# Five of the last fifteen pair sums of a graph network's expert layer moved to GpSimd

## The chip, the cores and the metric

The kernel runs on one core of one Trainium2 chip. The metric is device time in microseconds (us) of one execution, from runs of the whole program; the change touches only its last stage, some 260 us of 5900. All data is float32 but for a few tables.

## What is computed

The program is a graph network layer followed by a mixture of four experts, for 12500 nodes of 256 features. Cut to what the change touches:

```python
x = x + gnn(layernorm(x), src, dst, edge_weight)
# ffn: per node, scores of 4 experts from a graph attention (GAT) over 131072 edges
scores = layernorm(agg).reshape(M, HEADS, NUM_EXPERTS).mean(1)
topk_s, topk_i = top_k(scores, 2)
w = softmax(topk_s)
for ei in range(NUM_EXPERTS):
    g = where(topk_i == ei, w, 0).sum(-1)
    hh = gelu(x @ W1[ei] + b1[ei])
    out = out + g[..., None] * (hh @ W2[ei] + b2[ei])
return x + out
```

All four expert outputs are computed for every node, and the last stage multiplies them by the gates `g` and adds them up.

## The kernel before

The nodes lie in 98 tiles of 128, one node to a partition. Two tiles make a pair; there are 49 pairs, 0 to 48. An earlier stage has written, for each pair, the outputs of the four experts (with the residual and the bias in them) to `y_dram`: 2 tiles x 4 experts x 256 features, 1024 KB a pair. The last stage, `combine`, reads them back into sixteen slots in SBUF (`y_of(i)`, slot i modulo 16; four of the slots are `ys_ahead`, twelve are `ys`), weights them with the gates and writes 256 KB a pair to the output.

The gates are worked out on VectorE in six parts of tiles, `PART = [0, 10, 28, 48, 68, 88, 98]`, so part 4 holds pairs 34 to 43 and part 5 holds pairs 44 to 48. For each part `gates(part)` (lines 1770 to 1825) is a chain of some thirty small operations, each waiting for the one before; at three places it asks ScalarE for an exponential, a square root and another exponential (`weights`, `deviation`, `gate`), and waits for it at lines 1784, 1802 and 1821. The gates come out in `sc` (line 1825), and `s_gates` is raised. The rows of the graph attention that the gates need are gathered by GpSimd, 98 gathers at line 1679, first of all in this stage; GpSimd does nothing else in it.

A pair is summed in one of two ways. VectorE (`pair`, lines 1827 to 1843) does a `tensor_scalar` for the first expert and three `scalar_tensor_tensor` for the others, for each of the two tiles: two operations of line 1836 and six of line 1839, the latter with two inputs in SBUF. TensorE multiplies with diagonal matrices of the gates (line 1750, sixteen matmul passes a pair in the trace, summed in PSUM); ScalarE makes the eight diagonals of a pair (line 1708) and copies the sum out of PSUM (line 1714). ScalarE does the diagonals of one pair ahead of the copy of the pair before it (`summed`). VectorE has every fourth pair of parts 0 to 4 and every second of part 5, so 34, 38, 42, 44, 46 and 48 among the last fifteen; TensorE has the other nine. VectorE takes its pairs of a part right behind that part's gates, and then goes on to the next part's gates. ScalarE puts the requests of the next part's gates between the pairs of a part: the first exponential after four TensorE pairs of the part, the square root after the fifth, the last exponential after the sixth.

SyncE's queue holds both stores and loads of the pairs, in the order of their numbers (`store` and `refill`, lines 1650 to 1671): store 0, store 1, store 2, load 16, store 3, load 17 and so on. A store waits for the sum of its pair, a load for the end of the store that empties its slot, and all behind it in the queue wait too. Load 48 stands behind store 34; behind it are the stores of 35 to 48 alone.

Of the kernel before, what the change touches and what calls it, by code (L numbers as in the profile page):

```python
# [9 lines left out]
ALU = mybir.AluOpType  # L10
# [4 lines left out]
P = 128  # L15
NODES = 12500
FEAT = 256
# [33 lines left out]
HEADS, EXPERTS = 4, 4  # L51
# [3 lines left out]
PAIRS = TILES // 2  # L55
# [8 lines left out]
SLOTS = 16  # L64
# [27 lines left out]
def build(nc, x, src, dst, edge_weight, W, b, W_gat, att_src, att_dst, b_gat, gamma, beta,  # L92
# [14 lines left out]
    with ExitStack() as top:  # L107
# [61 lines left out]
        attention_and_experts(nc, sem, m)  # L169
        layers.close()  # L170
        combine(nc, sem, b_gat, gamma, beta, out, m)


# [964 lines left out]
def load_pair(eng, m, i, k, y):  # L1138

    eng.dma_start(y, m.y_dram.rearrange("(t p) e f -> p t e f", p=P)[:, 2 * i:2 * i + 2, :, :]  # L1140
                  ).then_inc(m.s_load[k], 16)
# [445 lines left out]
def combine(nc, sem, b_gat, gamma, beta, out, m):  # L1587


    with ExitStack() as ctx:  # L1590
        def sb(name, shape, dt=F32):
            return ctx.enter_context(nc.sbuf_tensor(name, shape, dt))

        T = TILES
        PART = [0, 10, 28, 48, 68, 88, T]
        PARTS = len(PART) - 1
        BY_VECTOR = [i for n in range(PARTS) for i in range(PART[n] // 2, PART[n + 1] // 2)
                     if (i - PART[n] // 2) % (4 if n < PARTS - 1 else 2) == 0]
        BY_TENSOR = [i for i in range(PAIRS) if i not in BY_VECTOR]
        SUMS, DIAGS = 4, 3  # L1600
        ns = m.ns

# [11 lines left out]
        sc = sb("sc", [P, T, EXPERTS])  # L1614
# [7 lines left out]
        s_in, s_out, in0, out0 = m.s_load, m.s_store, m.loads, m.stores  # L1622
        s_gates = sem("f_gates_ready")
        s_dg, s_mm = sem("f_diagonals"), sem("f_pair_summed")
        s_done_v, s_done_t = sem("f_vector_pair_done"), sem("f_tensor_pair_done")

        out_t = out[0:FULL_TILES * P, :].rearrange("(t p) f -> p t f", p=P)

        def y_of(i):
            k = i % SLOTS  # L1630
            return m.ys_ahead[:, k] if k < AHEAD else ys_more[:, k - AHEAD]

        def out_of(i):
            return y_of(i)[:, :, 0, :]

        def loaded(i):
            return in0[i % SLOTS] + 16 * (i // SLOTS + 1)
# [3 lines left out]
        @block.sync  # L1641
        def _(sp):
            for k in range(AHEAD, SLOTS // 2):
                load_pair(sp, m, k, k, y_of(k))
            for n, a in enumerate((b_gat, gamma, beta)):
                sp.dma_start(vec[:, n, :], a.rearrange("(o c) -> o c", o=1).to_broadcast([P, HE])).then_inc(s_c, 16)
            for k in range(SLOTS // 2, SLOTS):
                load_pair(sp, m, k, k, y_of(k))

            def store(i):  # L1650
                k = i % SLOTS
                if i in BY_VECTOR:
                    sp.wait_ge(s_done_v, BY_VECTOR.index(i) + 1)
                else:
                    sp.wait_ge(s_done_t, BY_TENSOR.index(i) + 1)
                if i == PAIRS - 1:
                    sp.dma_start(out_t[:, T - 2, :], out_of(i)[:, 0, :]).then_inc(s_out[k], 16)
                    sp.dma_start(out[FULL_TILES * P:NODES, :], out_of(i)[0:LAST_ROWS, 1, :]).then_inc(s_out[k], 16)
                else:
                    sp.dma_start(out_t[:, 2 * i:2 * i + 2, :], out_of(i)).then_inc(s_out[k], 16)  # L1660

            def refill(i):
                k = i % SLOTS
                sp.wait_ge(s_out[k], out0[k] + 16 * (i // SLOTS))
                load_pair(sp, m, i, k, y_of(i))

            for i in range(PAIRS):
                store(i)
                if 0 <= i - 2 < PAIRS - SLOTS:
                    refill(i - 2 + SLOTS)  # L1670
            for k in range(SLOTS):
                sp.wait_ge(s_out[k], out0[k] + 16 * (len(range(k, PAIRS, SLOTS)) + (k == (PAIRS - 1) % SLOTS)))

        @block.gpsimd
        def _(pool):

            for part in range(PARTS):
                for t in range(PART[part], PART[part + 1]):
                    pool.indirect_dma_start(ns[:, t, :], None, m.state_dram,  # L1679
                                            bass.IndirectOffsetOnAxis(ap=m.last_pos[:, t:t + 1], axis=0)  # L1680
                                            ).then_inc(s_got[part], 16)

        @block.scalar
        def _(act):
# [17 lines left out]
            def diagonals(j):  # L1702
                tile = 2 * BY_TENSOR[j]
                if j >= DIAGS:
                    act.wait_ge(s_mm, j - DIAGS + 1)
                for t in range(2):
                    for e in range(EXPERTS):
                        q = act.activation(diag[:, j % DIAGS, t, e, :], m.ident[:], ACT.Identity,
                                           scale=sc[:, tile + t, e:e + 1])
                q.then_inc(s_dg, 1)  # L1710

            def out_of_psum(j):
                act.wait_ge(s_mm, j + 1)
                act.copy(out_of(BY_TENSOR[j]), psum[j % SUMS][:]).then_inc(s_done_t, 1)  # L1714

            def summed(n, start, stop):

                first = sum(i < PART[n] // 2 for i in BY_TENSOR)
                count = sum(i < PART[n + 1] // 2 for i in BY_TENSOR) - first
                if start == 0:  # L1720
                    act.wait_ge(s_gates, n + 1)
                for j in range(first + start, first + min(stop, count)):
                    diagonals(j)
                    if j > 0:
                        out_of_psum(j - 1)
# [12 lines left out]
            summed(PARTS - 1, 0, PAIRS)  # L1738
            out_of_psum(len(BY_TENSOR) - 1)

# [14 lines left out]
        def _(v):  # L1755
# [89 lines left out]
            for part in range(PARTS):  # L1845
                gates(part)
                v.sem_inc(s_gates, 1)
                for i in BY_VECTOR:
                    if PART[part] <= 2 * i < PART[part + 1]:
# [24 lines left out]
```

## Time and profile before

| | us |
|---|---|
| median of three runs | 5917.44 (5915.16 to 5923.17) |
| the execution in the profile | 5904.09 |
| its span, first to last instruction | 5902.1 |
| last gather of this stage on GpSimd ends | 5767.3 |
| last copy of a sum out of PSUM ends | 5898.96 |

Over the whole span TensorE is busy 58%, VectorE 35%, ScalarE 14% and GpSimd 46%. These shares belong mostly to earlier stages. The last stage begins near 5643 us; from about 5785 to 5890 the DMA engines are full, with some 410 GB/s. A page of the profile names engines PE (TensorE), PEld (its weight load), DVE (VectorE), ACT (ScalarE), POOL (GpSimd) and SP (SyncE); L1750 is line 1750 of the kernel.

### The profile page before, as it was taken

To read this page: it belongs to the slowest core of one execution; us is meant where nothing else is said; L and a number is where in the kernel's file an instruction comes from. 1 tells how busy PE (TensorE), PEld (TensorE's weight loads), DVE (VectorE), ACT (ScalarE), POOL (GpSimd) and SP (SyncE) were. 2 spreads that over 40 slices of the span, in tenths; PEclk is the share of its full clock that TensorE was granted. 3 is DMA by queue.
4 is the path that set the end of the run, shared out by engine and by line. 5 is a ranking of instruction groups with operands and counts; after the bars stand their busy time and mean duration, and the time that the engine had idled before them with its cause. 6 is when DMAs were issued, how large, how long until landed. Compare 5 with 4: busy or idle time off the path is not lost. (4 is left out here: it accounts for less than half of the span.)

```text
span 5902.1 us, 60303 instructions
## 1 busy us (share of the span) xinstructions
PE 3412.9 (58%) x13893; PEld 2606.7 (44%) x13894; DVE 2051.9 (35%) x6854; ACT 819.5 (14%) x2321; POOL 2720.3 (46%) x2817
## 2 busy tenths in 40 slices
PE   1455554555656666777622227955729285479917
PEld 0334343444444444555511016843618174368816
DVE  5554454444544545453200001321303022134336
ACT  3200000000001111111200001211102021122216
POOL 4566664555554445555477771053351705320050
PEclk6677687777777777889755558976859587689968
DMA  7533332222222222333111111121111111111138
GB/s 225 158 91 89 90 92 72 80 78 81 82 78 76 76 81 83 87 94 96 29 24 10 13 11 34 47 67 24 46 15 58 12 39 37 26 46 57 47 124 311
DMA packets 276744, 425.82 MB, mean 72 GB/s; under 512 B 59304, under 2 KB 210355, under 8 KB 275507
## 3 DMA queue, kind: packets, MB, share of 16 engines
q0 software_dynamic: 114208, 217.09, 14.8%
q1 hardware_dynamic: 64319, 114.73, 5.3%
q10 hardware_dynamic: 98004, 91.50, 4.9%
q8 instruction: 93, 1.52, 0.1%
q14 instruction: 120, 0.98, 0.1%
HBM read 317.12 MB, written 105.98 MB: 72 GB/s over the span
## 5 line engine op out<-in xcount | busy, mean ns | idle before, releaser
L710 POOL DMA_INDIRECT rows<-feats,src_t x1500 | 1450.9, 967 | 1205.2 <-PE node_sums L879 626.6
L879 PE MATMUL node_sums<-rows,ys_ahead 128*128 x3904 | 1185.4, 462 | 930.2 <-issue 450.0
L1255 POOL DMA_INDIRECT got<-row_dram,src_sorted x1024 | 1008.4, 985 | 1302.9 <-DMA state_dram<-got 986.5
L879 PEld LDWEIGHTS node_sums<-rows,ys_ahead 128*128 128x128 f32 x3904 | 865.2, 231 | 1211.7 <-issue 1070.2
L1338 PE MATMUL d_hidden<-d_yt,w 128*128 128x256 f32 x3136 | 814.4, 400 | 538.7 <-issue 536.9
L1349 PE MATMUL d_expert<-w,hid 128*128 128x256 f32 x3136 | 803.8, 397 | 529.9 <-issue 529.2
L1338 PEld LDWEIGHTS d_hidden<-d_yt,w 128*128 128x128 f32 x3136 | 623.3, 200 | 688.5 <-issue 613.0
L1349 PEld LDWEIGHTS d_expert<-w,hid 128*128 128x128 f32 x3136 | 623.0, 199 | 688.0 <-issue 612.7
L1401 DVE TENSOR_TENSOR yo<-d_expert,x_and_b 128x512 f32<-128x512 f32 x196 | 135.6, 692 | 2169.6 <-remote 1186.8
L1282 ACT ACTIVATE hid<-d_hidden,b1c 128x256 f32<-128x256 f32 x784 | 324.5, 471 | 2308.8 <-remote 1135.6
L940 DVE TENSOR_SCALAR ys_ahead<-iota,rel,ew_t 128x128 f32<-128x128 f32 x1952 | 567.6, 358 | 180.7 <-issue 116.3
L1057 DVE TENSOR_SCALAR ys_ahead<-iota_b,hist_columns 128x128 bf16<-128x128 bf16 (+1 forms) x2048 | 350.2, 273 | 98.3 <-issue 95.4
L769 ACT COPY edge_plan<-node_sums 128x256 f32<-128x256 f32 x98 | 36.5, 373 | 2383.7 <-remote 1691.5
L936 DVE TENSOR_SCALAR rel<-dst_t,step_base 128x4 f32 x488 | 117.4, 241 | 685.1 <-issue 304.0
L1053 DVE CAST hist_columns<-ys_ahead 128x16 f32<-128x16 bf16 x128 | 18.0, 194 | 406.7 <-remote 255.5
L1262 POOL DMA_INDIRECT first_row<-state_dram,first_end x1 | 0.9, 946 | 331.0 <-DMA state_dram<-got 331.0
L500 POOL DMA_INDIRECT adst_first<-node_dst,first_pos x98 | 96.3, 983 | 105.0 <-DVEq L1104 67.1
L1750 PE MATMUL f_sum<-ys,gate_diagonals 128*128 128x256 f32 x384 | 92.8, 404 | 77.9 <-issue 77.9
L867 PE MATMUL x_product<-edge_plan 128*128 128x256 f32 x400 | 121.7, 433 | 3.1 <-issue 3.1
L1750 PEld LDWEIGHTS f_sum<-ys,gate_diagonals 128*128 128x128 f32 x384 | 77.0, 203 | 93.3 <-issue 81.9
L1679 POOL DMA_INDIRECT edge_plan<-state_dram,last_pos x98 | 93.7, 956 | 31.8 <-issue 29.6
L867 PEld LDWEIGHTS x_product<-edge_plan 128*128 128x128 f32 x400 | 87.8, 219 | 17.7 <-issue 2.4
(303 smaller groups left out, 2430.1 us busy)
## 6 DMA issues: line engine op xcount, KB each, us to landing
y_dram<-yo ACTq DMA_DIRECT2D x196, 256.0 KB
ys<-y_dram SPq DMA_DIRECT2D x36, 1024.0 KB
rows<-feats,src_t POOLq DMA_INDIRECT x1500
got<-row_dram,src_sorted POOLq DMA_INDIRECT x1024
ys_ahead<-y_dram SPq DMA_DIRECT2D x13, 1024.0 KB
x_dram<-edge_plan ACTq DMA_DIRECT2D x98, 128.0 KB
d_x<-x_dram ACTq DMA_DIRECT2D x49, 256.0 KB
ys_ahead<-in_x ACTq DMA_DIRECT2D x97, 128.0 KB
```

The lines of the kernel that those rows point to most:

```text
L710: pool.indirect_dma_start(rows[:, g % RING, j, :], None, feats, bass.IndirectOffsetOnAxis(ap=m.src_t[:, g * GT + j:g * GT + j + 1], axis=0 ...
L867: t = pe.matmul(psX[:, 0:FEAT], sums_t[:, k * P:(k + 1) * P], w_t[:, k, :], start=False, stop=(k == HALVES - 1))
L879: t = pe.matmul(psA[:, ds(((code >> 1) & 1) * 512, FEAT)], hot[:, r, j, :], rows[:, ds((code >> 2) & (RING - 1), 1), j, :], start=False, s ...
L936: v.tensor_scalar(rel[:, r, :], m.dst_t[:, ds(g * GT, GT)], m.step_base[:, ds(s, 1)], None, ALU.subtract).then_inc(s_rel, 1)
L940: t = v.tensor_scalar(hot[:, r, j, :], m.iota[:], rel[:, r, j:j + 1], m.ew_t[:, ds(g * GT + j, 1)], ALU.is_equal, ALU.mult)
L1057: c.inc(v.tensor_scalar(t[:, q % 2, j, :], iota_b[:, 0:wide], col[:, q % 2, n, j:j + 1], None, ALU.is_equal))
L1255: pool.indirect_dma_start(got[:, k, j, 0:ROWF], None, m.row_dram, bass.IndirectOffsetOnAxis(ap=m.src_sorted[:, BEGIN[b] + j:BEGIN[b] + j + ...
L1282: t = act.activation(hid[:, e % 2, 2 * q + f, :], psL[(e % 2) * 2 + q][:, f, :], ACT.Gelu, bias=b1c[:, e, 2 * q + f:2 * q + f + 1])
L1338: t = pe.matmul(psL[(e % 2) * 2 + q][:, f, :], w1[:, h, e, (2 * q + f) * P:(2 * q + f + 1) * P], yt[:, k, h, :], start=(h == 0), stop=(h = ...
L1349: q = pe.matmul(psO[e % 2][:, t, :], hid[:, e % 2, f, t * P:(t + 1) * P], w2[:, f, e, :], start=(f == 0), stop=(f == FB - 1))
L1401: v.tensor_tensor(yo[:, e, :, :], psO[e % 2][:], xb[:, e, :, :], ALU.add).then_inc(s_yo, 1)
L1750: q = pe.matmul(psum[j % SUMS][:, t, :], diag[:, j % DIAGS, t, e, :], y_of(i)[:, t, e, :], start=(e == 0), stop=(e == EXPERTS - 1))
```

## The change

Of the last fifteen pairs, GpSimd sums 36, 38, 40, 42 and 46. VectorE sums 34, 44 and 47, TensorE 35, 37, 39, 41, 43, 45 and 48. Pairs 0 to 33 stay as they were. GpSimd does its pairs after its gathers. For each it waits for the gates of the part and for the load, and then does three operations in place, each waiting for the one before: a multiplication of all 2 x 4 x 256 elements of a partition with the gates, a sum of experts 0 and 1 with 2 and 3 (1024 elements), and a sum of the two that are left (512). SyncE's stores of these pairs wait for the third operation.

```diff
-        BY_VECTOR = [i for n in range(PARTS) for i in range(PART[n] // 2, PART[n + 1] // 2)
-                     if (i - PART[n] // 2) % (4 if n < PARTS - 1 else 2) == 0]
-        BY_TENSOR = [i for i in range(PAIRS) if i not in BY_VECTOR]
+        BY_POOL = [36, 38, 40, 42, 46]
+        BY_VECTOR = [i for n in range(PARTS - 2) for i in range(PART[n] // 2, PART[n + 1] // 2)
+                     if (i - PART[n] // 2) % 4 == 0] + [34, 44, 47]
+        BY_TENSOR = [i for i in range(PAIRS) if i not in BY_VECTOR and i not in BY_POOL]
...
+        s_done_p = sem("f_gpsimd_sums")
...
                     sp.wait_ge(s_done_v, BY_VECTOR.index(i) + 1)
+                elif i in BY_POOL:
+                    sp.wait_ge(s_done_p, 3 * (BY_POOL.index(i) + 1))
                 else:
...
+            for i in BY_POOL:
+                pool.wait_ge(s_gates, 1 + max(n for n in range(PARTS) if PART[n] <= 2 * i))
+                pool.wait_ge(s_in[i % SLOTS], loaded(i))
+                y, n = y_of(i), 3 * BY_POOL.index(i)
+                pool.tensor_tensor(y, y, sc[:, 2 * i:2 * i + 2, :, None].to_broadcast([P, 2, EXPERTS, FEAT]), ALU.mult
+                                   ).then_inc(s_done_p, 1)
+                pool.wait_ge(s_done_p, n + 1)
+                pool.tensor_tensor(y[:, :, 0:2, :], y[:, :, 0:2, :], y[:, :, 2:4, :], ALU.add).then_inc(s_done_p, 1)
+                pool.wait_ge(s_done_p, n + 2)
+                pool.tensor_tensor(y[:, :, 0, :], y[:, :, 0, :], y[:, :, 1, :], ALU.add).then_inc(s_done_p, 1)
```

## Rows read from the trace of the kernel before

**Rows 1.** Chain of waits, its last stretch: start us, length us, engine, line.
```profile
5768.12 6.12 PE f_sum L1750 x16
...
5883.38 3.69 PE f_sum L1750 x16
...
5887.74 10.61 PE f_sum L1750 x48
...
5898.37 0.59 ACT ys L1714
```

**Rows 2.** Timeline of SyncE's queue: start, length, line, count; loads L1140, stores L1660.
```profile
5860.65 0.38 SPq L1140 DMA_DIRECT2D ys<-y_dram  x1
...
5876.95 0.56 SPq L1660 DMA_DIRECT2D out<-ys_ahead  x1
5879.69 0.38 SPq L1140 DMA_DIRECT2D ys_ahead<-y_dram  x1
...
5899.40 0.47 SPq L1657 DMA_DIRECT2D out<-ys_ahead  x1
```

**Rows 3.** Busy time by stretch, 5870 to 5880: engines, granted clock, DMA share, GB/s.
```profile
5870.00:5880.00 10.00, 10.00 (x48) 8.72 (x47) 7.19 (x23) 8.56 (x26) 0.00 (x0) 1.00 1.04 413
```

**Rows 4.** Timeline of VectorE; in brackets the idle time before and its releaser.
```profile
5859.74 0.24 DVE L1825 TENSOR_TENSOR sc<-f_ge,one 128x80 f32<-128x80 f32 x1
...
5860.92 3.09 DVE L1839 SCALAR_TENSOR_TENSOR ys_ahead<-ys_ahead,sc 128x256 f32<-128x256 f32 x6
...
5869.49 0.74 DVE L1836 TENSOR_SCALAR ys<-ys,sc 128x256 f32<-128x256 f32 x2 [1.71 <-DMA ys<-y_dram]
...
5873.27 0.19 DVE L1779 TENSOR_TENSOR f_w<-edge_plan,one 128x40 f32<-128x40 f32 x1
...
5876.08 0.33 DVE L1785 TENSOR_TENSOR num<-edge_plan,f_w 128x160 f32<-128x160 f32 x1 [2.11 <-ACT f_w L1689]
...
5876.56 0.19 DVE L1787 TENSOR_TENSOR src_sorted<-edge_plan,f_w 128x40 f32<-128x40 f32 x1
...
5881.06 0.22 DVE L1803 RECIPROCAL one<-one 128x10 f32<-128x10 f32 x1 [0.31 <-ACT one L1694]
...
5885.41 0.20 DVE L1822 TENSOR_TENSOR f_ge<-f_ge,src_sorted 128x40 f32<-128x40 f32 x1 [1.75 <-ACT f_ge L1700]
...
5886.12 0.20 DVE L1825 TENSOR_TENSOR sc<-f_ge,one 128x40 f32<-128x40 f32 x1
...
5892.81 2.46 DVE L1839 SCALAR_TENSOR_TENSOR ys_ahead<-ys_ahead,sc 128x256 f32<-128x256 f32 x6
```

**Rows 5.** Timeline of ScalarE, the first exponential of part 5's gates.
```profile
5875.77 0.27 ACT L1689 ACTIVATE f_w<-f_w 128x80 f32<-128x80 f32 x1
```

**Rows 6.** GpSimd's instructions by line and shape: count, busy us, mean ns, idle us.
```profile
L325 POOL MEMSET ones<- 128x128 f32 x1 | 0.2, 195 | 0.0
...
L737 POOL MEMSET ys_ahead<- 128x512 f32 x1 | 0.5, 525 | 0.0
...
L334 POOL TENSOR_SCALAR_AFFINE_SELECT ident<-ident 128x128 f32<-128x128 f32 x1 | 0.3, 285 | 0.0
```

**Rows 7.** Timeline of GpSimd, its last gather.
```profile
5766.36 0.94 POOL L1679 DMA_INDIRECT edge_plan<-state_dram,last_pos  x1 [0.30 <-issue]
```

**Rows 8.** Timelines of earlier stages: gathers beside VectorE operations with one or two inputs.
```profile
2859.28 1.62 DVE L1098 TENSOR_REDUCE node_row<-ys_ahead 128x352 f32<-128x1408 f32 x1
2860.42 0.97 POOL L500 DMA_INDIRECT adst_first<-node_dst,first_pos  x1 [0.30 <-issue]
...
2861.49 1.62 DVE L1102 TENSOR_TENSOR node_row<-node_row,rstd_all 128x1408 f32<-128x1408 f32 x1
2861.70 2.25 POOL L500 DMA_INDIRECT adst_first<-node_dst,first_pos  x1 [0.30 <-issue]
...
2585.96 1.22 DVE L1032 TENSOR_TENSOR seg_keep<-edge_plan 128x1023 f32<-128x1023 f32 x1
2586.06 1.94 POOL L710 DMA_INDIRECT rows<-feats,src_t  x1 [0.30 <-issue]
```

## Prediction

> **What bounds the kernel now.** I first read the chain of waits. Its last pieces are TensorE's matmuls of line 1750 and one copy by ScalarE [rows 1]: three pairs take 10.61 us, some 3.5 us each, and the last copy ends at 5898.96. Then the SyncE queue: everything after that copy is the issue of the last three stores and their landing, 3.1 us to the span's end at 5902.1 [rows 2]. The queue also tells that loads no longer bound the end: the last load (pair 48) is issued at 5879.69, behind the store of pair 34. A load takes nearly 9 us to arrive: pair 42 is issued at 5860.65 [rows 2] and VectorE, which waits for it, starts at 5869.49 [rows 4]. So pair 48 is there at about 5888.5, ten microseconds before the end. From 5870 to 5880 TensorE is 100% busy, VectorE 72%, ScalarE 86%, GpSimd 0, and the DMA engines are full [rows 3]; the bound is passing from the transfers to TensorE and its helper ScalarE. Third, VectorE: the gates of part 4 end at 5859.98, pair 34 follows, and the gates of part 5 run from 5873.27 to 5886.32. Last, ScalarE [rows 5], because VectorE waits for it inside the gates: 2.11 us for the exponentials that ScalarE starts at 5875.77, and 0.31 and 1.75 us later [rows 4].
>
> **What is removed.** TensorE loses two of its last nine pairs (36 and 40; 46 was VectorE's, 47 goes to VectorE and 48 comes to TensorE). VectorE has three pairs in place of six. The largest gain is what TensorE's chain gives up. With VectorE undisturbed, the gates of part 5 still wait for the exponentials at 5875.77, as those come after four pairs of part 4 on ScalarE before and after; the later 1.75 us fall away, since ScalarE comes sooner to its last step. Gates at 5884.6, diagonals of 45 to 5887.1, copy of 43 to 5887.7, diagonals of 48 to 5890.1, matmuls of 48 (3.7 us [rows 1]) to 5893.8, copy to 5894.4, two stores and landing 2.75: 5897.2, that is -5 us or -0.08%. No more can come of it: pair 48 isn't loaded before 5888.5.
>
> **What is added: the price of one pair on GpSimd.** Each pair is a multiplication over 2048 elements of a partition, a sum of 1024 and one of 512: 3584 elements, all with two inputs in SBUF. No row of before shows such an operation on GpSimd. The nearest are its memsets and its select [rows 6]. A memset of 128 elements takes 0.195 us and one of 512 takes 0.525: 0.86 ns for an element and 0.085 fixed. The select of 128, which also reads one input, takes 0.285: the read adds 0.09, or 0.70 ns an element. Two reads make 0.86 + 2 x 0.70 = 2.27 ns: 4.73, 2.41 and 1.25 us, together 8.4 us a pair. The lower bound is the memset's rate with all reads hidden, 3.3 us a pair; the upper is twice the select's rate, 2 x 1.56 ns, 11.5 us. I take 8.4, because two reads are nearest to a select with one read more. The Trainium skill (GPSIMD Engine Reference, § 3.1) gives 4497 ns for a two-input add of 2048 on GpSimd and advises VectorE for such work; no run here shows it. By it a pair would be some 7.9 us (an estimate), and the sum below 2.5 us shorter.
>
> **When it can start.** GpSimd's last gather ends at 5767.3 [rows 7]; the cover for five pairs is real, 135 us of an idle engine. But pair 36 needs the gates of part 4, so it begins at about 5860.2, with its load long there. The three operations wait for each other; between its gathers GpSimd loses 0.30 us [rows 7], so a free pair takes 8.4 + 2 x 0.3 = 9.0.
>
> **What it meets.** VectorE works in the same stretch, with operations of two SBUF inputs: six in pair 34 and some twenty in the gates of part 5. Does that matter? The rows of the earlier stages say so [rows 8]. A gather on GpSimd takes 0.95 us. One that starts at 2861.70, 0.21 us after a VectorE product of 1408 elements (to 2863.11), takes 2.25, longer by 1.30: about what was left of the product. One at 2586.06 beside a product to 2587.18 takes 1.94, again longer by what was left. Beside a reduction with one input (2859.28 to 2860.90) a gather takes 0.97. So a VectorE operation of two inputs keeps GpSimd out until it is over. Whether GpSimd's operation keeps VectorE out likewise can't be seen in before, since a gather touches SBUF only shortly: its price lies between nothing and the whole GpSimd operation. I take the whole operation, because rows 8 show waiting to the end of an instruction and no slow sharing. The Trainium skill (SBUF — State Buffer, § Who interferes with whom) says just that: whichever of the two starts first has the shared port for its whole instruction. The trace agrees for the half that it shows.
>
> **The sum.** Then the engines take turns: one operation of GpSimd, one of VectorE (0.5 us), so a GpSimd pair lasts 8.4 + 3 x 0.5 = 9.9. Pair 36 ends at 5870.1, pair 38 at 5880.0. In these six turns VectorE gets the six two-input operations of pair 34 (alone they take 3.09 [rows 4]): done at 5880.0 for 5863.9. That is past 5876.95, when SyncE comes to store 34 [rows 2], so the load of 48 moves some 3 us, which nobody waits for. During pair 40 the three operations of lines 1779 to 1781 pass, the third at 5889.8; ScalarE answers at 5890.2. During pair 42 lines 1785 and 1786 pass; GpSimd is done at 5899.3 and now waits for the gates itself. The rest of the gates, from line 1787, takes 9.76 in before (5876.56 to 5886.32 [rows 4]), less the 1.75 that no longer arise: 8.0, to 5907.3. Only now can pairs 44 to 48 be summed. GpSimd takes 46 from 5907.5 to 5916.9 (8.4 and two turns). VectorE gets two operations of pair 44 in the turns, the other four by 5918.6, and pair 47 by 5921.5 (0.6 for its first two operations, 2.46 for the six [rows 4]). TensorE, idle for some 25 us, may be as slow as behind its long idle stretch before 5768, 6.12 a pair [rows 1]: 48 copied by 5921.7, about the same. From there 3.1 us: 5924.6, that is 22.5 us more than 5902.1. Generally the end is 5882.6 plus five times the price of a pair. If VectorE gets two operations into each gap, pair 34 and the gates come sooner, but GpSimd later by as much: the same steps give 5922.6, so the order of the turns matters little.
>
> The execution in the profile took 5904.09 us, 2 more than its span; the runs have a median of 5917.44, 13 higher. I put the difference on the median: 5940. About 0.2% (11.8 us) is what a measurement can tell from no change.
>
> **Rivals.** (a) *Both engines run freely.* For it: no row shows VectorE held up. Against it: rows 8. Then GpSimd's own length decides: 5860.2 + 5 x 9.0 = 5905.2 for pair 46, its store and what follows 3.6: 5908.8, +7, no change that can be told. It becomes slower by 0.2% only from 9.4 us a pair. (b) *GpSimd is cheap*, under 5 us a pair, reads hidden behind writes: even with turns pair 42 is over by 5886 and TensorE's shorter chain sets the end, -5 us at best and +5 at the most. Taking turns costs over 0.2% only from 6.3 us a pair (5882.6 + 5 x 6.3 = 5914); this is the point that decides the sign of the verdict. Against: the select's 0.285. (c) *Only GpSimd waits*: rows 8 show no more than that. Each of its fifteen operations then starts up to 0.3 us later than with the gap alone, behind a VectorE operation of 0.5, and VectorE is on time: 5908.8 + 15 x 0.3 = 5913.3 at most, +11, still just no change. Against: a GpSimd operation of 4.7 us that holds nothing while it reads would be unlike the product of 1.62 us that held all. (d) *The change moves nothing*: if some other wait, such as the last load, ended the span anyhow. Against: pair 48's load is ten microseconds early.
>
> **How the numbers follow.** Taking turns at 6.3 us a pair or more: 0.60. Free engines: 0.15, of it 0.02 above 9.4 us a pair. Only GpSimd waits: 0.10, of it 0.02 above 8.5 us a pair, where it passes 11.8. Cheap GpSimd: 0.10. Nothing moves: 0.05. Slower by over 0.2%: 0.60 + 0.02 + 0.02 = 0.64, less 0.02 for terms unseen: 0.62. Nothing known gains 11.8 us; 0.02 for faster. The rest, 0.36, is no change. The range: from rival (b) at -4 (5914) to taking turns at nearly the upper price (5882.6 + 5 x 11.1 = 5938, +36): 5953.
>
> **What would show it.** In the profile after: GpSimd's multiplication near 4.7 us and the sums near 2.4 and 1.25; the scalar_tensor_tensor operations of pair 34 (0.485 each in before) spread over some 20 us, with one or more as long as a GpSimd operation; lines 1779 to 1825 of part 5 ending near 5907 and not 5886; the last chain through VectorE's line 1839 or line 1750 behind the gates. If the gates of part 5 end before 5890, taking turns is wrong and GpSimd's own end decides; if the multiplication is under 3 us, the price is.

## The result, and the profile after

The change makes the kernel slower by 0.2%: 5930.05 us against 5915.52 (medians of 32 runs each), a ratio of 1.0020 with an interval of 1.0013 to 1.0028, that is 8 to 17 us (the two medians alone differ by 14.5). The direction is the one forecast, and the time lies within the forecast's range; the size, 12 us by the ratio, is little more than half of the 22.5. The forecast drew a line at 0.2%, above which it called a change measurable; the interval has that line inside it, so on which side the change lies isn't decided.

The two profiled executions themselves don't measure it: 5904.09 lies below every timed run of before, 5952.14 (span 5950.3) above every one of after. Most of their distance lies ahead of the changed work. Part 4's gates, before which no instruction was altered on any engine, end at 5859.98 in before [rows 4] and at 5895.32 here, 35.3 later; in the runs below they end anywhere from 5868.3 to 5933.7. So all that follows is counted from there, and "the tail" is the time from the end of part 4's gates to the end of the span: 42.1 us in before, 55.0 in after, 12.9 more. That is 0.22%, inside the measured interval.

VectorE after (start, length, engine, line, operation, in brackets the idle time before; lines moved by 15, so 1851 is 1836 of before, 1854 is 1839, 1794 is 1779, 1840 is 1825):

```profile
5895.08 0.24 DVE L1840 TENSOR_TENSOR sc<-f_ge,one 128x80 f32<-128x80 f32 x1
5895.48 6.17 DVE L1851 TENSOR_SCALAR ys_ahead<-ys_ahead,sc 128x256 f32<-128x256 f32 x2 [0.16 <-DVE sc L1840]
5901.69 15.32 DVE L1854 SCALAR_TENSOR_TENSOR ys_ahead<-ys_ahead,sc 128x256 f32<-128x256 f32 x6
5916.92 1.25 DVE L1794 TENSOR_TENSOR f_w<-edge_plan,one 128x40 f32<-128x40 f32 x1
5918.21 3.52 DVE L1795 TENSOR_TENSOR seg_keep<-f_w 128x40 f32<-128x40 f32 x1
5921.77 2.42 DVE L1796 TENSOR_TENSOR f_w<-f_w,seg_keep 128x80 f32<-128x80 f32 x1
5924.59 1.03 DVE L1800 TENSOR_TENSOR num<-edge_plan,f_w 128x160 f32<-128x160 f32 x1 [0.39 <-ACT f_w L1704]
...
5933.34 0.20 DVE L1840 TENSOR_TENSOR sc<-f_ge,one 128x40 f32<-128x40 f32 x1
```

The chain of waits ends so (start, length, engine, tile, line):

```profile
5933.70 6.17 DVE ys L1851 x2
5939.87 3.46 DVE ys L1854 x6
5943.32 0.53 DVE ys L1851 x2
5943.85 1.98 DVE ys L1854 x5
5945.83 0.40 DVEq L1590
```

The six operations of pair 34 took 3.09 us in before [rows 4] and take 15.32; an operation on 40 elements (line 1795) takes 3.52, and in before it took 0.20:

```profile
5873.50 0.20 DVE L1780 TENSOR_TENSOR seg_keep<-f_w 128x40 f32<-128x40 f32 x1
```

Part 5's gates end 38.2 us after part 4's (before: 26.3), and the chain goes through them and VectorE's pairs 44 and 47, no longer through TensorE [rows 1]. TensorE is drawn into the wait: ScalarE makes the diagonals of pair 43 only behind the first exponential of part 5's gates, for which it waits 13.06 us, and TensorE then starts that pair after a gap of 12.94:

```profile
5926.99 5.75 PE L1765 MATMUL f_sum<-ys,gate_diagonals 128*128 128x256 f32 x16 [12.94 <-issue]
```

GpSimd in the same stretch:

```profile
5895.46 3.60 POOL L1691 TENSOR_TENSOR ys<-ys,sc 128x2048 f32<-128x2048 f32 x1 [92.91 <-DVEq L1862]
5899.14 2.35 POOL L1694 TENSOR_TENSOR ys<-ys 128x1024 f32<-128x1024 f32 x1
5901.57 1.27 POOL L1696 TENSOR_TENSOR ys<-ys 128x512 f32<-128x512 f32 x1
5902.80 3.78 POOL L1691 TENSOR_TENSOR ys<-ys,sc 128x2048 f32<-128x2048 f32 x1
5906.66 2.42 POOL L1694 TENSOR_TENSOR ys<-ys 128x1024 f32<-128x1024 f32 x1
5909.16 1.33 POOL L1696 TENSOR_TENSOR ys<-ys 128x512 f32<-128x512 f32 x1
...
5924.18 1.26 POOL L1696 TENSOR_TENSOR ys<-ys 128x512 f32<-128x512 f32 x1
5933.68 3.60 POOL L1691 TENSOR_TENSOR ys<-ys,sc 128x2048 f32<-128x2048 f32 x1 [8.24 <-DVEq L1862]
...
5939.79 1.27 POOL L1696 TENSOR_TENSOR ys<-ys 128x512 f32<-128x512 f32 x1
```

Four pairs follow each other at 7.65 us or less, with VectorE's operations ending at their joints; then GpSimd waits 8.24 us for the gates that it held up. Two narrower windows show single operations of VectorE: the first starts 0.02 us after GpSimd's product and ends 0.16 us behind it, the second starts within the product of pair 40 (5910.45 to 5914.24) and ends 0.28 us behind it.

```profile
5895.48 3.74 DVE L1851 TENSOR_SCALAR ys_ahead<-ys_ahead,sc 128x256 f32<-128x256 f32 x1 [0.16 <-DVE sc L1840]
...
5910.81 3.71 DVE L1854 SCALAR_TENSOR_TENSOR ys_ahead<-ys_ahead,sc 128x256 f32<-128x256 f32 x1
```

At the very end there is a line that the forecast left out. It is GpSimd's drain at the end of the stage's block (count, duration in ns, start), first of before, then of after:

```profile
L1590 POOLq DRAIN  x1: 23963/23963/23963, 5752.3 to 5752.3; - x1
```
```profile
L1590 POOLq DRAIN  x1: 10305/10305/10305, 5939.8 to 5939.8; - x1
```

In before it is over at 5776, long before the end. In after it ends at 5950.1, 9.0 us behind GpSimd's last sum, and is the last thing before the end: SyncE's queue, done with its stores, waits 1.1 us. The profile infers TensorE's queue as what released it, but that queue's own drain was over at 5943.4, and a run without GpSimd's drain, below, ends sooner.

### The profile page after: what moved, and what is told of

Same layout as the page of the kernel before. It is cut to its first block and busy times, and to the rows that moved or that the text cites. A ratio compares the mean times of both kernels' runs of the same rounds, so it can differ in the third digit from the quotient of the medians.

```text
span 5950.3 us, 60215 instructions
## 1 busy us (share of the span) xinstructions
PE 3395.8 (57%) x13861; PEld 2604.8 (44%) x13862; DVE 2069.7 (35%) x6830; ACT 812.6 (14%) x2303; POOL 2750.3 (46%) x2832
## 5 line engine op out<-in xcount | busy, mean ns | idle before, releaser
L891 PE MATMUL counts<-ys_ahead 128*128 128x98 bf16 x1024 | 66.5, 216 | 57.6 <-issue 57.6
```

## The experiments

The theory is that VectorE and GpSimd keep each other out, one whole instruction at a time. The rivals are GpSimd's own length alone, that only GpSimd waits, and the new program as such. Apart from the last, each experiment is one profiled execution, so tails and durations are compared, and not the times of whole executions. The tails of after and of two runs that left all durations as they were (`square` and `op_prices`, below) agree within 0.1 us.

**GpSimd's sums left out.**

```diff
-                pool.tensor_tensor(...)   # the three sums of a pair and their waits
+                pool.sem_inc(s_done_p, 3)
```

> GpSimd's three operations a pair are left out (pairs 36, 38, 40, 42 and 46 are stored unsummed); the sharing between VectorE and TensorE is that of the change. I count the tail: from the end of part 4's gates to the end of the span, 42.1 us in before and 55.0 in after. Taking turns: VectorE is free again, pair 34's operations of line 1854 (1839 in before) take 0.485 us each, part 5's gates end 24.6 us after part 4's, and the tail is 37.2, 5 under before. GpSimd's own length as the whole cause: the same. If neither engine's meeting but something else of the new program (its layout, the longer code) made the time: still near 55.

VectorE's durations are those of before (3.09 us for the six), the gates of part 5 end after 24.6 us as expected, and the tail is 40.2: the change's loss is gone, so it was GpSimd's sums that made it. But 40.2 is not 37.2. Most of what fell short shows in TensorE's timeline, where pair 45, behind a gap of 5.07 us, takes 6.31 in place of 3.69,

```profile
5906.82 6.31 PE L1759 MATMUL f_sum<-ys,gate_diagonals 128*128 128x256 f32 x16 [5.07 <-issue]
```

and in the busy time of that stretch (columns as in [rows 3]): the granted clock is 0.57, near the lower of its two levels (1.2 of 2.4 GHz), after the idle gap.

```profile
5906.80:5912.97 6.17, 6.15 (x17) 4.95 (x18) 3.43 (x10) 2.74 (x9) 0.00 (x0) 0.57 1.00 350
```

**Writes only.**

```diff
-                pool.tensor_tensor(...)   # the three sums of a pair
+                for q, part in enumerate((y, y, y, y[:, :, 0:1, :], y[:, :, 0:2, :], y[:, :, 0, 0:128])):
+                    pool.memset(part, 0.0).then_inc(s_done_p, 1)   # and a wait between
```

> Each of GpSimd's sums is replaced by memsets of about its length (three of 2048 elements a pair, then 512, 1024 and 256, some 7.7 us), each waiting for the one before: GpSimd is as busy, on the same slots, at the same place, but reads nothing (the five pairs come out as zeros). Taking turns over reads: VectorE's two-input operations keep their 0.485, part 5's gates end near 25 us after part 4's, GpSimd ends pair 46 at 38 and the tail is some 42. Taking turns whatever GpSimd does: as after, VectorE's operations up to 1.9 us long and a tail of 50 or more. GpSimd's length as the whole cause: some 42 as well, so VectorE's durations tell.

VectorE's timeline, pair 34:

```profile
5868.46 3.80 DVE L1849 TENSOR_SCALAR ys_ahead<-ys_ahead,sc 128x256 f32<-128x256 f32 x2 [0.16 <-DVE sc L1838]
5872.30 3.09 DVE L1852 SCALAR_TENSOR_TENSOR ys_ahead<-ys_ahead,sc 128x256 f32<-128x256 f32 x6
```

The two-input operations run as if GpSimd weren't there, though it is busy without a break for 37.4 us:

```profile
5868.42 37.42 POOL L1692 MEMSET ys<- 128x2048 f32 x30 [92.34 <-DVEq L1860]
```

So GpSimd's length or mere presence isn't what stretches them: it takes a GpSimd operation that reads. Whether one with a single input would do it, no run tried. The gates of part 5 end after 25.4. A miss beside it: the two operations of line 1849 (one input) do wait, 3.80 in place of 0.74. And the tail is 46.8, not 42: the last store is issued at 39.5, and SyncE's queue then waits 5.6 us for GpSimd's drain.

**The same without the drain.**

```diff
-        block = ctx.enter_context(nc.Block())
+        block = ctx.enter_context(nc.Block(no_gpsimd_drain=True))
```

> The kernel with memsets in place of GpSimd's sums, without the drain that GpSimd makes at the end of the stage's block. With it (run writes_only) the last store's issue ended at 39.5 us after part 4's gates, its landing some 2 later, and the span at 46.8; GpSimd's drain lasted until 46.5. If the drain holds the end: a tail of 41 to 42. If the drain only waits for something that ends late anyhow: still near 46.8.

The tail is 41.4, 5.4 less. The drain does hold the end when GpSimd's last work is late.

**Pair 34 to TensorE.**

```diff
-                     if (i - PART[n] // 2) % 4 == 0] + [34, 44, 47]
+                     if (i - PART[n] // 2) % 4 == 0] + [44, 47]
```

> Pair 34 goes from VectorE to TensorE, so VectorE has only the gates while GpSimd sums four pairs. Taking turns: the gates start 21 us sooner, but each two-input operation of them waits for one of GpSimd's; the twelve operations of GpSimd let twelve through by 30 us, so the gates end at 36 to 37 in place of 38.2 and the tail is 53 (after: 55.0). If pair 34's eight blocked operations were the whole loss (gates too short to be hurt): gates end at 25, tail 42.

The gates of part 5 end after 37.6 us, and the tail is 54.3: as expected from turns, to 1.3 us. A look at both engines at one place, VectorE first, then GpSimd:

```profile
5889.72 1.75 DVE L1800 TENSOR_TENSOR num<-edge_plan,f_w 128x160 f32<-128x160 f32 x1 [9.23 <-ACT f_w L1704]
...
5895.16 3.65 DVE L1803 TENSOR_TENSOR num<-num,f_tmp 128x160 f32<-128x160 f32 x1
5898.73 2.37 DVE L1804 SCALAR_TENSOR_TENSOR src_sorted<-src_sorted,f_w 128x40 f32<-128x40 f32 x1
5901.14 0.40 DVE L1805 RECIPROCAL src_sorted<-src_sorted 128x40 f32<-128x40 f32 x1
5901.57 0.99 DVE L1806 TENSOR_TENSOR num<-num,src_sorted 128x160 f32<-128x160 f32 x1
```
```profile
5880.34 3.61 POOL L1691 TENSOR_TENSOR ys<-ys,sc 128x2048 f32<-128x2048 f32 x1
...
5895.03 3.60 POOL L1691 TENSOR_TENSOR ys<-ys,sc 128x2048 f32<-128x2048 f32 x1
5898.71 2.34 POOL L1694 TENSOR_TENSOR ys<-ys 128x1024 f32<-128x1024 f32 x1
5901.12 1.26 POOL L1696 TENSOR_TENSOR ys<-ys 128x512 f32<-128x512 f32 x1
```

Each two-input operation of VectorE is as long as GpSimd's beside it; the reciprocal, with one input, takes its usual 0.40 in the midst of one; the next, again with two, waits to its end. The product at 5880.34 ran while VectorE waited for ScalarE (idle from 5880.5 to 5889.7), and took 3.61: the price without a turn.

**Pieces.** All of GpSimd's operations are cut into 256 elements.

```diff
+                for t in range(2):
+                    for e in range(EXPERTS):
+                        pool.tensor_tensor(y[:, t, e, :], y[:, t, e, :], sc[:, 2 * i + t, e:e + 1].to_broadcast([P, FEAT]),
+                                           ALU.mult).then_inc(s_done_p, 1)
...
```

> GpSimd's operations are cut into pieces of 256 elements (eight products, four and two sums a pair, all that is independent without a wait between), so each is short. Taking turns by whole instructions: a VectorE operation of two inputs now waits for one piece at most, so those of line 1854 in pair 34 take 1 us or less each in place of up to 3.7, and pair 34 is summed some 8 us after part 4's gates (after: 21.5). Part 5's gates wait for ScalarE at 15.8 as in before and end near 31 (after: 38.2). GpSimd pays its fixed price fourteen times, 9 to 10 us a pair, and ends pair 46 at 48 to 50: a tail of 52 (after 55.0). If VectorE were kept out by GpSimd's whole work on a pair and not by the single instruction: the same waits as in after.

```profile
5892.12 4.48 DVE L1859 SCALAR_TENSOR_TENSOR ys_ahead<-ys_ahead,sc 128x256 f32<-128x256 f32 x6
```

The longest of the six is 0.719 us in place of 3.71, pair 34 is summed after 6.0 us in place of 21.7, and the gates end after 31.7. So what a VectorE operation waits for is one instruction of GpSimd. GpSimd pays for it with 9.0 to 10.1 us a pair and ends pair 46 at 48.7, as expected; the tail is 57.9 and not 52. SyncE's last wait, 5.6 us until the drain is over, is nearly the whole difference. So the gates came 6.5 us sooner than in after, and the end 2.9 later.

**What prices GpSimd's operations.** Three runs. First the second input is a whole tensor and not a repeated gate:

```diff
-                pool.tensor_tensor(y, y, sc[:, 2 * i:2 * i + 2, :, None].to_broadcast([P, 2, EXPERTS, FEAT]), ALU.mult
+                pool.tensor_tensor(y, y, y, ALU.mult
```

> GpSimd multiplies each element with itself in place of the gate (the five pairs come out wrong): the second input is then a whole tensor and not one number repeated 256 times. If the short multiplication of after (3.60 us, forecast 4.73) is owed to the repeated input, it now takes 2048 x 2.29 ns (the rate of the 1024-element sum, 2.35 us) = 4.7 us, a GpSimd pair 8.75 in place of 7.65, and the tail grows by 5 x 1.1 to 60.5. If a multiplication is just cheaper than a sum: 3.6 us and 55.

The product takes 3.60 and the tail is 55.0: repetition of the gate isn't what makes it cheap. Then the arithmetic:

```diff
+                op = [(ALU.add, ALU.add, ALU.add), (ALU.mult, ALU.mult, ALU.mult), (ALU.subtract, ALU.mult, ALU.mult),
+                      (ALU.mult, ALU.add, ALU.add), (ALU.mult, ALU.add, ALU.add)][BY_POOL.index(i)]
```

> GpSimd's operations are exchanged to price them (three of its pairs come out wrong): pair 36 adds in all three places, pair 38 multiplies in all three, pair 40 subtracts in the first and multiplies in the others; 42 and 46 stay as they were. If the arithmetic sets the price (a sum slower than a product), the first operation of 36 takes 2048 x 2.29 ns = 4.7 us in place of 3.60, and those of 38 on 1024 and 512 elements some 1.8 and 0.9 in place of 2.35 and 1.27. If the shape sets it (the whole pair in one run of 2048, the sums over parts of a pair), 3.6, 2.35 and 1.27 whatever the arithmetic. VectorE waits as in after either way; the tail (end of part 4's gates to end of span) is 55 to 56.

```profile
5873.50 3.60 POOL L1693 TENSOR_TENSOR ys<-ys,sc 128x2048 f32<-128x2048 f32 x1 [93.70 <-DVEq L1864]
...
5884.71 2.42 POOL L1696 TENSOR_TENSOR ys<-ys 128x1024 f32<-128x1024 f32 x1
```

The first is now a sum, the second a product: 3.60 and 2.42, as in after at the same places, and the tail is 54.9. Arithmetic doesn't matter. Last the inputs and the runs:

```diff
+                first, second = [(y[:, 0], y[:, 1]), (y[:, 0], y[:, 0]), (y[:, :, 0:2, :], y[:, :, 0:2, :]),
+                                 (y, sc[:, 2 * i:2 * i + 2, :, None].to_broadcast([P, 2, EXPERTS, FEAT])), (y, y)][j]
```

> Only GpSimd's first operation of a pair is exchanged, to find what makes its 2048 elements cheap (1.76 ns each in after, against 2.30 in the sum of 1024); three pairs come out wrong. Pair 36: 1024 elements in one run, two different inputs; pair 38: 1024 in one run, the tile with itself; pair 40: 1024 in two runs, with itself; pair 42 with the gates as in after; pair 46: 2048 with itself. If a different second input sets the price: 36 takes 2.35, 38 and 40 some 1.85. If the number of runs does: 36 and 38 take 1.85, 40 takes 2.35. If neither, but a fixed price and a rate that falls with size: 2.35 for all three. 42 and 46 take 3.60.

```profile
5933.85 2.36 POOL L1694 TENSOR_TENSOR ys<-ys 128x1024 f32<-128x1024 f32 x1 [94.59 <-DVEq L1865]
...
5939.95 2.08 POOL L1694 TENSOR_TENSOR ys<-ys 128x1024 f32<-128x1024 f32 x1
...
5945.90 2.07 POOL L1694 TENSOR_TENSOR ys<-ys 128x1024 f32<-128x1024 f32 x1
```

Two different tiles: 2.36. A tile with itself, in one run or in two: 2.08 and 2.07, of which some 0.18 is a VectorE operation at the start, as in after between 3.78 and 3.60, so about 1.9 (an estimate). The number of runs plays no part. A second tensor costs more; with a gate repeated, or the same tile again, 2048 elements take 3.60 us, 1.76 ns each. 2048 elements of two different tensors were not run.

**The gates ahead, without GpSimd**, a try to beat both kernels, on the kernel before. VectorE makes part 5's gates right behind part 4's and sums seven of the last fifteen pairs after that; ScalarE's first exponential comes after one pair.

```diff
+                     if (i - PART[n] // 2) % 4 == 0] + [34, 36, 38, 42, 44, 46, 47]
...
+                k = 4 if n < PARTS - 1 else 1
+                summed(n - 1, 0, k)
                 weights(n)
...
+                    if part < PARTS - 2 and PART[part] <= 2 * i < PART[part + 1] or part == PARTS - 1 and i >= 34:
```

> Built on the kernel before, without GpSimd: VectorE works out part 5's gates right behind part 4's and then sums 34, 36, 38, 42, 44, 46 and 47; ScalarE makes the first exponential of part 5 after one pair of part 4 in place of four; TensorE has 35, 37, 39, 40, 41, 43, 45, 48. If the late gates of part 5 and TensorE's chain are what holds before's end, the gates are there 15 us after part 4's in place of 26.3, TensorE has no gap and its eight pairs end at 32 to 33, and the tail is 36 to 37 in place of 42.1: 5 to 6 us, 0.1%, at the edge of what five rounds show. If the last load (some 28.5 us after part 4's gates) or pair 34's later store hold the end: 42 or more.

The gates of part 5 are there after 16.4 us, but the tail is 40.0: VectorE's seven pairs of 2.9 us last until 36.9. 2 us are gained in the trace, and the timing can't tell it from before: ratio 0.9997, interval 0.9983 to 1.0010. It beats after by its tail, and before by nothing that can be measured.

## Why the prediction came out right in kind and wrong in size

**What bounds the kernel before, what is removed.** TensorE's chain did lose its place. The gain of 5 us was too large: removed work alone gave 1.9 (42.1 to 40.2). TensorE, after waiting for the gates, came back at a granted clock of 0.57 and took 6.31 for pair 45. The step gave pair 45 no time of its own, as if it were over when pair 48's diagonals are there; 48 had to wait for it. In the change itself this played no part. There the pair behind the gap took 5.75, near the 6.12 that the sum allowed for, and TensorE's last copy ended 2.3 us ahead of VectorE's last sum.

**The start.** Pair 36 began 0.14 us behind part 4's gates (5895.46 against 5895.32), as said, with its load there.

**What they meet.** Right, and the half that before couldn't show is now shown: VectorE's two-input operations wait for the whole of a GpSimd instruction (3.71 beside a product of 3.79; 0.719 at most in pair 34 when GpSimd's are cut in pieces), and not for one that only writes (3.09 for six). The Trainium skill (SBUF — State Buffer, § Who interferes with whom) states both, and these runs agree. Rivals (a) and (c), of free engines and of GpSimd alone waiting, are out, since VectorE waits. So is (b), which wanted a pair under 5 us: its three operations take 7.22. So is (d): the tail moved by 12.9. One thing the step missed: the two `tensor_scalar` of pair 34, which have one tensor input, waited as well (6.17 us for 0.74). So eight operations and not six took turns, and pair 34 was summed 21.7 us behind part 4's gates, for a forecast of 20.0, though GpSimd was quicker than forecast.

**The price of a pair: the first term that failed.** The mechanism was right, and two terms of the sum were too large; this is the first. The step put every element at 2.27 ns, for two reads, and a pair at 8.4 us; without turns it took 7.22. The sums fit: 2.35 and 1.27 for a forecast of 2.41 and 1.25. The product took 3.60 for 4.73, as its second input is no second tensor (at 1024 elements two tensors cost some 0.45 us more than one taken twice); at 1.76 ns an element it lies near the select's 1.56, the row that the step had in hand [rows 6] and took as one read only. The Trainium skill (GPSIMD Engine Reference, § 3.1) has 4497 ns for 2048 elements of a two-input add; the runs show 3.60 with a repeated input, sum or product, and none had two different inputs at that size. For two different inputs the runs' rate from 512 to 1024 elements, (2.36 - 1.27) / 512 = 2.13 ns, is near the page's 2.6 cycles at 1.2 GHz (2.17 ns, an estimate from the page).

**The turn: the second.** The sum gave each turn 0.5 us, the length of VectorE's operation. In after GpSimd's operations are 0.06 to 0.19 longer with a waiting two-input operation at their start (3.78, 2.42 and 1.33 for 3.60, 2.35 and 1.27), and follow each other at 0.1 or less. VectorE's operation overlaps the beginning of the next GpSimd instruction in the rows. A pair lasted at most 7.65 and not 9.9.

Both together: the forecast had GpSimd's fourth pair over 39.3 us behind part 4's gates (5899.3), and it was over at 30.1. Of the 9.2 us less, the price makes 4 x 1.18 = 4.7 and the turns the rest, 4.5. The remaining gates took 8.1, as forecast (8.0), so the gates of part 5 end at 38.2 in place of 47.3. From there to VectorE's last sum 12.7 us passed in place of 14.2, as pair 46 was shorter too. Then it was 4.1 in place of 3.1, for the drain. In all 9.1 + 1.5 - 1.0 = 9.6 less than 22.5: 12.9, the measured tail.

**The drain: a step that was missing.** GpSimd's drain was in the kernel before, under 126 us of other work; the forecast named the sums that moved onto the idle engine, but not what this engine still does at the block's end. It cost some 1.1 us here, SyncE's wait; the change itself was not run without it. It would have been the whole end with rival (a): pair 46 at 5905.2 and 9 us of drain give +12 in place of +7 (an estimate).

**The delayed load.** The load of pair 48 waited for store 34 as said, and nobody waited for it.

## What to carry to other kernels

An idle engine isn't a free one: before moving elementwise work to GpSimd, look at which two-input operations VectorE has in the same stretch, since each of them then lasts as long as the GpSimd instruction that it meets, however small it is itself, and a chain of small ones pays at every link. Short GpSimd instructions let VectorE through sooner, but have a price of their own: here the gates came 6.5 us sooner and GpSimd's pairs lasted 9.0 to 10.1 us in place of 7.65, so the end came later. And count what an engine does after its last operation: a drain that was hidden becomes the end when the engine works late.

## What the runs showed of the hardware that was not expected

- GpSimd's drain at the end of a block was over 9.0 us after its last operation in before, in after, behind memsets and behind the pieces; leaving it out took 5.4 us off a tail of 46.8. Why it is so long stays open.
- VectorE's `tensor_scalar` on 256 elements, with one tensor input, waits for GpSimd too, and even for its memsets (two in 6.17 us beside sums and 3.80 beside memsets, in place of 0.74), while the `scalar_tensor_tensor` of the same pair didn't wait for memsets (3.09 for six) and a reciprocal in the midst of a GpSimd sum kept its 0.40.
- A GpSimd operation with two inputs is cheaper when the second is a repeated number or the same tile (about 1.9 us for 1024 elements of one tile taken twice, against 2.36 with two tiles; 3.60 for 2048 with either), and sum, difference and product cost the same.
- How much of VectorE's waiting operation lies under GpSimd's next instruction can't be read from the two timelines, which overlap by up to 0.3 us there; only the sum, 7.65 us a pair, is sure.
